# Causal attention with its diagonal tiles split at 64 queries and their corners packed

## The edit

A diagonal tile of 128 keys is cut at 64 queries. Above the cut, in its first 64 queries, only its first 64 keys count: this 64x64 corner is taken out. The remaining main parts are 448, 320, 192 and 64 queries wide (all 128 keys); the first and the fourth share one 512-wide bank ("outer"), the second and the third another ("inner"). The sixteen corners of a query block (four tiles, four heads) are packed into one double bank of 128 partitions by 2 x 256: two pairs of heads in the two halves of the partitions, with the mask added by matmuls. Their weighing takes V from a new copy, `corner_V`, which has zeros for the other pair of heads in each half of the partitions; SyncE fills it for each unit with two transfers from V. GpSimd masks 64 queries of each main part. A buffer of `probs` now holds two heads, and there are eight of them.

```diff
-    TILE_LIST = [(s, t, max(0, (t - TB * TURN[s]) * P)) for s in range(SLICES) for t in range(TB * (TURN[s] + 1))]
+    H = P // 2
+    WHOLE, CORNERS = "whole", "corners"
+    SPANS = {WHOLE: ((None, 0, BT, 0),),
+             "outer": ((0, H, BT - H, 0), (3, 3 * P + H, H, BT - H)),
+             "inner": ((1, P + H, BT - P - H, 0), (2, 2 * P + H, BT - 2 * P - H, BT - P - H))}
+    STEP_LIST = [(s, kind, t) for s in range(SLICES)
+                 for kind, t in [(WHOLE, t) for t in range(TB * TURN[s])] + [("outer", 0), ("inner", 0), (CORNERS, 0)]]
...
-    SCORE_BUFS, PROB_BUFS = 3, 4
-    LEAD = {0: 4, P: 4, 2 * P: 5, 3 * P: 4}
+    SCORE_BUFS, PROB_BUFS = 3, 8
+    LEAD = {WHOLE: 4, "outer": 4, "inner": 4, CORNERS: 5}
...
-        SCORES += [(at, p) for p in (((0, 1),) if TILE_LIST[g][2] >= 2 * P else ((0,), (1,)))]
+        SCORES += [(at, p) for p in ((None,) if STEP_LIST[g][1] == CORNERS else (0, 1))]
...
# SyncE
+                def load_corner_values(u):
+                    g, b = group_and_batch(u)
+                    rows = k["V"][0:H, g, SEQ_TILES * b:SEQ_TILES * (b + 1)]
+                    for side in range(2):
+                        heads = slice(2 * side, 2 * side + 2)
+                        sp.dma_start(corner_V[H * side:H * side + H, :, heads, :], rows[:, :, heads, :]).then_inc(corner_in, 16)
...
+                sp.wait_ge(corner_ok, 1)
+                load_corner_values(0)
                 for c in chunks_of(0, LONG[0]):
                     load_chunk(c)
                 load(sp, 1, 1)
                 for u in range(UNITS):
                     g, b = group_and_batch(u)
+                    if u:
+                        sp.wait_ge(pv_ok, NT * u)
+                        load_corner_values(u)
                     for s, q in enumerate(TURN):
                         last = u == UNITS - 1 and s == SLICES - 1
                         sp.wait_ge(result_ok, SLICES * u + s + 1)
...
                     if u + 2 < UNITS:
                         sp.wait_ge(scores_ok, END[NT * (u + 1) - 1])
                         load(sp, u + 2, u % 2)
...
# GpSimd
+                    for _, _, _, to in SPANS[kind]:
+                        block_of = probs[:, s % PROB_BUFS, :, to:to + H]
+                        pool.affine_select(out=block_of, in_=block_of, compare_op=ALU.is_ge, fill=0.0, base=H,
+                                           pattern=[[0, 2], [1, H]], channel_multiplier=-1).then_inc(mask_ok, 1)
...
# ScalarE
+                for s, (at, part) in enumerate(SCORES):
+                    width = width_of(part)
+                    if s >= PROB_BUFS:
+                        act.wait_ge(pv_ok, SCORES[s - PROB_BUFS][0] + 1)
                     act.wait_ge(scores_ok, s + 1)
+                    act.activation(probs[:, s % PROB_BUFS, :, 0:width], ps_s[s % SCORE_BUFS][:, :, 0:width], ACT.Exp
+                                   ).then_inc(exp_ok, 1)
...
# TensorE, scores of the corners
+                        for p, h in itertools.product(range(2), range(2)):
+                            rows = slice(HALF * h, HALF * h + H)
+                            pe.matmul(out[H * p:H * p + H, h, 0:TB * H].rearrange("p (d c) -> p d c", c=H), corner_mask[rows, :],
+                                      corner_ident[rows, :, :], start=True, stop=False)
+                        for d, p, h in itertools.product(range(TB), range(2), range(2)):
+                            t0 = q * BT + d * P
+                            last = pe.matmul(out[H * p:H * p + H, h, H * d:H * d + H],
+                                             K[j][HALF * h:HALF * h + USED_ROWS, p, t0:t0 + H].bitcast(F32),
+                                             Q[j][HALF * h:HALF * h + USED_ROWS, p, t0:t0 + H].bitcast(F32), start=False, stop=(d == TB - 1))
...
# TensorE, weighing of the corners
+                    if kind == CORNERS:
+                        if g == LAST[0]:
+                            pe.wait_ge(corner_in, 32 * (u + 1))
+                        slot = probs[:, (END[at] - 1) % PROB_BUFS]
+                        for d, h in itertools.product(range(TB), range(HG)):
+                            last = pe.matmul(ps_o[32 * h:32 * h + DH + 1, s % 2, P * d:P * d + H],
+                                             corner_V[:, TB * TURN[s] + d, h, :], slot[:, h % 2, H * d:H * d + H],
+                                             start=False, stop=(d == TB - 1))
```

More of the change, by code:

```diff
@@ L720, in phase_attention, with spans @@
     TURN = (2, 0, 3, 1)
-    TILE_LIST = [(s, t, max(0, (t - TB * TURN[s]) * P)) for s in range(SLICES) for t in range(TB * (TURN[s] + 1))]
-    NT = len(TILE_LIST)
-    LAST = [max(g for g, (at, _, _) in enumerate(TILE_LIST) if at == s) for s in range(SLICES)]
-    DIAG = [g for g, (s, t, _) in enumerate(TILE_LIST) if t >= TB * TURN[s]]
+    H = P // 2
[5 more added lines that the diff above has]
+                 for kind, t in [(WHOLE, t) for t in range(TB * TURN[s])] + [("outer", 0), ("inner", 0), (CORNERS, 0)]]
+    NT = len(STEP_LIST)
+    LAST = [max(g for g, (at, _, _) in enumerate(STEP_LIST) if at == s) for s in range(SLICES)]
+    FIRST = [min(g for g, (at, _, _) in enumerate(STEP_LIST) if at == s) for s in range(SLICES)]
     STEPS = [(u, g) for u in range(UNITS) for g in range(NT)]
-    SCORE_BUFS, PROB_BUFS = 3, 4
-    LEAD = {0: 4, P: 4, 2 * P: 5, 3 * P: 4}
+    SCORE_BUFS, PROB_BUFS = 3, 8
+    LEAD = {WHOLE: 4, "outer": 4, "inner": 4, CORNERS: 5}
     SCORES, END = [], []
     for at, (_, g) in enumerate(STEPS):
-        SCORES += [(at, p) for p in (((0, 1),) if TILE_LIST[g][2] >= 2 * P else ((0,), (1,)))]
+        SCORES += [(at, p) for p in ((None,) if STEP_LIST[g][1] == CORNERS else (0, 1))]
         END.append(len(SCORES))
+    MASKS, MASKED = 0, []
+    for at, (_, g) in enumerate(STEPS):
+        MASKS += 0 if STEP_LIST[g][1] in (WHOLE, CORNERS) else 4
+        MASKED.append(MASKS)
+    def spans(g):
+        s, kind, t = STEP_LIST[g]
+        return [(t if d is None else TB * TURN[s] + d, first, width, at) for d, first, width, at in SPANS[kind]]
     SPREAD_AFTER = [5 if q == 0 else 3 for q in TURN]
@@ L744, in phase_attention @@
         out_hi, out_lo = sb("attention_hi", [P, 2, BT], F32R), sb("attention_lo", [P, 2, BT], F32R)
-        probs = sb("probs", [P, PROB_BUFS, HG, BT], F32)
+        probs = sb("probs", [P, PROB_BUFS, 2, BT], F32)
+        corner_V = sb("corner_V", [P, SEQ_TILES, HG, DH + 1], F32)
+        corner_mask, corner_ident = sb("corner_mask", [P, H], BF16), sb("corner_ident", [P, TB, H], BF16)
         sums = sb("weighted", [P, 2, BT], F32)
@@ L748, in phase_attention @@
         inv = sb("inv_denominator", [P, BT], F32)
-        result = sb("attention_result", [P, BT], F32)
         pick_f32 = sb("denominator_pick_f32", [P, HG, 32], F32)
@@ L766, in chunks_of @@
             return [c for c in (first, first + 1) if c < CHUNKS]
+        corner_ok, corner_made, corner_in = sems(k, "corner", "ok made in")
         ones_in, pick_ok, zero_ok, scores_ok, exp_ok, mask_ok, pv_ok, sums_ok, picked_ok, norm_ok, result_ok = sems(
@@ L774, in phase_attention, with width_of @@
         with nc.Block() as block:
[L776 to L780, removed]
+            def width_of(part):
+                return TB * H if part is None else BT
             def store_result(eng, g, b, s, n):
@@ L843, in _ @@
             def _(pool):
+                pool.memset(corner_V[:, :, :, :], 0.0).then_inc(corner_ok, 1)
                 pool.memset(pick_f32[:, :, :], 0.0).then_inc(pick_ok, 1)
@@ L847, in _ @@
                                    base=-DH, pattern=[[-32, HG], [0, 32]], channel_multiplier=1).then_inc(pick_ok, 1)
[L848 to L855, removed]
+                for s, (at, part) in enumerate(SCORES):
+                    kind = STEP_LIST[STEPS[at][1]][1]
+                    if kind in (WHOLE, CORNERS):
+                        continue
+                    pool.wait_ge(exp_ok, s + 1)
+                    for _, _, _, to in SPANS[kind]:
+                        block_of = probs[:, s % PROB_BUFS, :, to:to + H]
+                        pool.affine_select(out=block_of, in_=block_of, compare_op=ALU.is_ge, fill=0.0, base=H,
+                                           pattern=[[0, 2], [1, H]], channel_multiplier=-1).then_inc(mask_ok, 1)
             @block.scalar
             def _(act):
[L859 to L866, removed]
+                for s, (at, part) in enumerate(SCORES):
+                    width = width_of(part)
+                    if s >= PROB_BUFS:
+                        act.wait_ge(pv_ok, SCORES[s - PROB_BUFS][0] + 1)
                     act.wait_ge(scores_ok, s + 1)
-                    act.activation(out, score_block(s, parts, off), ACT.Exp).then_inc(exp_ok, 1)
+                    act.activation(probs[:, s % PROB_BUFS, :, 0:width], ps_s[s % SCORE_BUFS][:, :, 0:width], ACT.Exp
+                                   ).then_inc(exp_ok, 1)
                 act.wait_ge(pv_ok, NT * UNITS)
@@ L884, in _ @@
```

(51 more changed lines are left out.)

## The program it belongs to

```python
q, k, v = (heads of layernorm(x) @ W.T)              # 2 batches, 16 heads of width 16, 2048 tokens
mask = jnp.triu(jnp.full((s, s), -1e8), k=1)
scores = jnp.einsum('bhqd,bhkd->bhqk', q, k) / sqrt(16) + mask
attn = jax.nn.softmax(scores, axis=-1)
out = jnp.einsum('bhqk,bhkd->bhqd', attn, v)
```

## The kernel as it stood

| | |
|---|---|
| median of 3 runs | 1699.84 us |
| span of the profiled execution | 1699.4 us |
| attention stage, by its exps | 102.7 to about 611 us |
| TensorE matmul busy, whole span | 1587.1 us |
| ScalarE busy, whole span | 941.8 us |
| 102 to 612 us: TensorE, ScalarE, GpSimd busy | 506.56, 504.74, 91.41 us |
| same stretch: scores matmuls' wait for the exp | 81.1 + 64.8 + 62.0 us |

### One profiled run, no edit

How to read it: one execution, slowest core, us unless ns; L and a number is a source line. 1 busy time by engine, 2 the same in 40 slices (tenths; PEclk the granted TensorE clock), 3 DMA queues, 4 the chain that set the end, 5 groups by cost and what they waited for, 6 DMA issues and landing times. The chain is left out here.

```text
span 1699.4 us, 30767 instructions
## 1 busy us (share of the span) xinstructions
PE 1587.1 (93%) x10259; PEld 1103.2 (65%) x10260; DVE 939.6 (55%) x1843; ACT 941.8 (55%) x1458; POOL 442.3 (26%) x496
## 2 busy tenths in 40 slices
PE   6989999999999979999799999999579988997998
PEld 5833333333333348888578888888468977996887
DVE  6726656666545557788433333333356655756785
ACT  5779999999999954444122222222243344343332
POOL 0101121121121114656222222222333013002665
PEclk9989999999999989999899999999789998998999
DMA  7892856856724158224711111111402020000001
GB/s 236 216 252 91 193 163 144 197 161 143 168 37 70 24 174 321 76 72 155 263 54 50 49 49 53 47 52 52 139 25 75 1 75 1 1 1 4 26 31 44
DMA packets 88103, 169.40 MB, mean 100 GB/s; under 512 B 13588, under 2 KB 47892, under 8 KB 84852
## 3 DMA queue, kind: packets, MB, share of 16 engines
q1 hardware_dynamic: 80716, 146.83, 30.6%
q0 software_dynamic: 7152, 21.01, 3.8%
q10 hardware_dynamic: 128, 0.13, 0.1%
HBM read 96.67 MB, written 71.26 MB: 99 GB/s over the span
## 5 line engine op out<-in xcount | busy, mean ns | idle before, releaser
L983 PE MATMUL ps_o<-probs,V 128*17 128x512 f32 (+3 forms) x2560 | 293.4, 536 | 1.4 <-POOL probs L854 1.2
L868 ACT ACTIVATE probs<-ps_third 128x1024 f32<-128x1024 f32 x192 | 200.5, 1044 | 1.1 <-PE ps_third L966 1.1
L868 ACT ACTIVATE probs<-ps_second 128x1024 f32<-128x1024 f32 (+1 forms) x192 | 199.9, 1041 | 1.3 <-PE ps_second L966 0.5
L854 POOL TENSOR_SCALAR_AFFINE_SELECT probs<-probs 128x512 f32<-128x512 f32 x128 | 91.4, 727 | 419.1 <-ACT probs L868 418.9
L868 ACT ACTIVATE probs<-ps_first 128x1024 f32<-128x1024 f32 (+1 forms) x192 | 189.7, 988 | 2.0 <-PE ps_first L966 1.5
L1750 DVE COPY slot_hT<-ps_hT 128x512 f32<-128x512 f32 x71 | 49.1, 692 | 195.5 <-PE ps_hT L1792 195.5
L1800 PE MATMUL ps_slot_y<-we_out,slot_hT 128*128 x568 | 134.9, 380 | 2.5 <-issue 1.7
L2320 POOL TENSOR_TENSOR h_lo<-h,h_hi 128x512 fp32r<-128x512 f32 x64 | 89.5, 1415 | 177.8 <-DVE h L2362 177.8
L2199 ACT ACTIVATE probs<-ps_s,neg_row_max 128x512 f32<-128x512 f32 (+2 forms) x80 | 49.3, 624 | 120.0 <-DVE neg_row_max L2147 120.0
L1711 POOL DMA_INDIRECT routed_rows<-slot_y,home_row x71 | 69.3, 976 | 171.5 <-ACT slot_y L1730 166.8
L1800 PEld LDWEIGHTS ps_slot_y<-we_out,slot_hT 128*128 128x128 f32 x568 | 102.5, 190 | 14.7 <-issue 3.7
(11 more groups left out here) (318 smaller groups left out, 4195.9 us busy)
## 6 DMA issues: line engine op xcount, KB each, us to landing
weight_parts<-weight_hi SPq DMA_DIRECT2D x20, 512.0 KB, 4.4
weight_parts<-weight_lo SPq DMA_DIRECT2D x20, 512.0 KB, 5.1
we_hi<-weight_parts SPq DMA_DIRECT2D x19, 512.0 KB, 5.7
we_lo<-weight_parts SPq DMA_DIRECT2D x19, 512.0 KB, 12.7
slot_rows<-slots_in SPq DMA_DIRECT2D x71, 128.5 KB, 2.0
qk_parts<-qk_hi SPq DMA_DIRECT2D x32, 256.0 KB, 4.6
qk_parts<-qk_lo SPq DMA_DIRECT2D x32, 256.0 KB, 5.7
we_hi<-attended_parts SPq DMA_DIRECT2D x16, 512.0 KB, 7.5
```

The costliest lines, as they stand in the source:

```text
L854: pool.affine_select(out=block_of, in_=block_of, compare_op=ALU.is_ge, fill=0.0, base=0, pattern=[[0, HG], [1, P]], channel_multiplier=-1) ...
L868: act.activation(out, score_block(s, parts, off), ACT.Exp).then_inc(exp_ok, 1)
L983: last = pe.matmul(ps_o[32 * h:32 * h + DH + 1, s % 2, off:BT], k["V"][:, group, SEQ_TILES * b + t, h, :], probs[:, at % PROB_BUFS, h, off ...
```

## On the chip

Run time went up by 9.6%.

The kernel takes 1862.91 us (median of 4 runs, 1860.11 to 1868.26) against 1699.84 us before: ratio 1.0956, 95% interval 1.0938 to 1.0974, so 163 us more. The profiled execution's span is 1858.5 us against 1699.4 us.

What follows compares the result with a forecast made beforehand. ScalarE's exps were taken to set the pace, with TensorE stopping for late corner values: 1700 - 20 (shorter exps) + 153 (six units' stops) + 3 (unit 7) + 10 (lower clock) = 1846 us, range 1812 to 1882 us.

Steps and rivals of the forecast that it cites:

- Time of arrival: Units 1 to 6: corner values land some 46 us after a unit's start, needed at about 18.5; TensorE stops about 27 us.
- The packets' own time: Corner values' transfers: 2048 small packets add 6 us to their arrival, a guess between nothing and one more queue's worth.
- ScalarE's stock: At each stop of TensorE: ScalarE has some 1.8 us of scores in hand, leaving 25.5 us, 153 us for six units.
- The clock: After each pause of TensorE: a lower clock adds perhaps 10 us in all.
- The unit without loads ahead: Unit 7: no loads stand ahead of its corner values, so it loses only about 3 us.
- The gain of the shorter exps: Query block's diagonal on ScalarE: five exps instead of six, 4608 elements instead of 5120, save 0.67 us, about 20 us overall.
- TensorE's slack: Attention stage: TensorE mostly waits for ScalarE, so it should take the added small matmuls, mostly in concurrent quadrants.
- The sum: Whole kernel: 1700 - 20 + 153 + 3 + 10 = 1846 us; slower by over 0.3% given 93%.

## Looking back

### Why the prediction was right, and the steps that missed

**The main cause.** The attention runs in eight units (one batch and four heads each), and a unit takes four blocks of 512 queries. The two transfers that bring a unit its corner values stand in SyncE's order behind the stores of the unit before and behind ten loads of Q and K. TensorE gets to the weighing that needs them and does nothing else until they have landed. The trace after the change has six such stops, of 21.5 to 24.5 us and 138.5 us in all. With the transfers issued right after a unit's last weighing the kernel took 1719.6 us instead of 1862.9. With nothing but the two transfers and the wait added to the kernel before (1702.9 us beside it) it took 1857.6 us.

**Time of arrival: right in its mechanism, a little long.** The prediction held that transfers are served in order, since the last of the ten loads landed 19.9 us after their issue, and put the arrival 46 us after a unit's start, the need at 18.5 us and the stop at 27 us. Measured in unit 2: weighing 43.8 us after the last weighing of unit 1 (262.7 to 306.5), the stop from 282.1 us, 19.3 us after it, 24.5 us long. This is the longest stop; the six are 23.1 us on average, 4 us below the 27. With the two transfers issued behind the stores but ahead of the ten loads, they landed after 2.9 to 3.8 us instead of about 20, the waits for them fell to 4.7 us in all, and the kernel took 1727.1 us. The Trainium skill, DMA: Bandwidth & Descriptors, section on queues, rings and completion order, says that each DMA engine consumes the descriptors of one issuing queue in ring order; these landing times agree, although by the same section completion as a whole isn't guaranteed to be first in, first out.

**The packets' own time: roughly right.** The guess of 6 us for 2048 packets of 136 bytes compares with 2.8 to 5.8 us from issue to landing where no load stood ahead. The Trainium skill, DMA: Bandwidth & Descriptors, section on why small descriptors are slow, says that transfers from SBUF to SBUF don't suffer the penalty that small ones with HBM do; a landing of 3 us is in line with that, though no run here moves the same packets to or from HBM.

**ScalarE's stock: wrong. The clock: right.** The prediction took 1.8 us off each stop for scores that ScalarE would still have in hand. ScalarE did work on for 0.9 us after TensorE had stopped in unit 2 (282.1 to 283.0), but its next scores came only 1.9 us after TensorE had started again (306.5 to 308.4), so that it stood idle for 25.4 us, 1 us longer than TensorE. In all six stops ScalarE's idle time is 144.0 us against TensorE's 138.5: what the stock covered was lost again, and more, at the restart. For a slower clock the prediction added some 10 us in all. After each of the six stops the granted clock was 0.50, 1.2 GHz, for the first 3 us of work; in unit 2 it stayed so for 3.5 us, in which TensorE did what takes 1.9 us at 2.4 GHz. That is 1.6 us, and about 10 us if the other five stops cost the same. A unit with a stop took 88.6 us on average where it had taken 63.3, so 25.2 us more, and six of them add 151 us, against the 153 + 10 of the prediction. The unit without loads ahead lost 1.2 us instead of 3.

**The gain of the shorter exps: wrong.** This is the step that missed most. The prediction said that a query block would save 0.67 us by five exps instead of six and fewer elements, 20 us in all, since TensorE's slack would take the additional small matmuls. The exps did get shorter (a block's diagonal takes ScalarE 4.1 us at its own pace instead of about 4.65 us), but nothing of it reached the end: with the corner values early, a quiet unit (one in which TensorE never stopped for long) took 63.20 us, as before the change (63.19). TensorE's diagonal work was now 4.86 us a block, more than ScalarE's 4.1 us, so that TensorE and no longer ScalarE set the pace in the block that has nothing but its diagonal: it took 4.63 us, as against 4.65 before the change. With most corner matmuls left out of the kernel with early values, 0.6 us of them per block, that block took 4.11 us, and a unit fell to 61.6 us. That brings back 1.6 us of the 2.2 us per unit that the shorter exps can give; where the rest stays is open. The stage's average, in which TensorE waits for the exps, had been taken for the slack of each part of it.

**The sum: close in part by luck.** The missing gain puts the forecast 20 us too low, and 1846 + 20 would be 1866 us against the measured 1862.9. But other terms missed too and cancel. The six stops with their clock were put 12 us too high and the last unit 2 us. The first unit's 3.5 us, of which a stop of TensorE of 2.0 us, for which the trace names no cause, is a part, and some 3 us outside the attention stage were not in the sum at all. Together they lead from 1866 us to the 1858.5 us of the profiled execution.

### What to carry to other kernels

A small transfer that an engine waits for belongs ahead of large ones in its issuer's program: take from a trace how long the last small transfer of a batch needs to land, add that to the issue time of the transfer that would stand behind it, and compare with the time of need. A condition that would allow the issue early (here the last weighing of the unit before) is worth nothing if the issuer reaches it late. And slack is a property of a stretch: before counting a saving on the engine that sets the pace, add up what the next engine has to do in the very block that gets shorter, with the new instructions in it.

### What was not expected of the hardware

In the changed kernel SyncE spent up to 11.7 us on issuing the second of the two corner transfers when the loads stood ahead of it, against 0.6 to 0.7 us when nothing did (0.67 us at most where they were issued ahead of the loads; with the early values one took 1.35 us). In all six units with loads ahead it was 7.6 us or more, so transfers that wait in the queue can hold up the engine that issues the next one as well.

In versions with the corner matmuls TensorE now and then issued nothing for a while, with no releaser in the trace: 2.0 us once in the changed kernel, 1.9, 3.1 and 1.6 us with early values, 4.2, 3.8 and 1.4 us with the values ahead of the loads. Neither the kernel before nor that kernel with the load and the wait alone, nor the one with most corner matmuls left out, shows such a stop. They have 10,259, 10,259 and 11,155 matmul instructions against 12,435. The DMA engines were fully busy at the stops. The clock fell behind most of them: it was 0.50 behind those of 4.2 and 3.8 us, 0.64 behind that of 3.1 us, 0.54 to 0.63 behind the three in the first unit, and still 1.00 behind that of 1.9 us. In the version with early values, the units with stops or with a late VectorE result take 65.0, 65.9 and 67.8 us instead of 63.2 to 63.5, which with the first unit's 3 us makes nearly all of the 12.6 us that its span has over the kernel before.

A late supply of instructions would fit this, and the traces have two hints of it, though no run tried it. In the first unit the stop falls at the same place in all three versions, within one group of corner scores, behind the first 6 of its 32 matmul records. And the queue that carries instructions moved one packet close to each of the seven stops, at the earliest 2 us before its start and at the latest 1.5 us after it, while it moves only 47 in the whole attention stage (31 in the kernel before, 37 with most corner matmuls left out). Nor is it settled why the version with most corner matmuls left out, at 61.6 us in its last units, took up to 66.3 us in its early ones and so gained nothing as a whole; its trace names waits of 2.0 and 1.7 us for VectorE's split of the sums and one of 1.3 us for a mask.
